# The sum over eight rows in a convolution: one strided sum per unit, or a tree of additions over four units

### What does this kernel compute?

```python
# first of the four layers; ctx is k and v, layernorm(x) is q; 16 heads of head_dim 8, L = 256
kv = jnp.einsum('bhil,bhjl->bijhl', k_, v_)
y = irfft(rfft(kv, n=2 * L) * rfft(ssm_kernel, n=2 * L))[..., :L]      # causal convolution along l
out = y + kv * D[None, None, None, :, None]
out = jnp.einsum('bijhl,bhil->bjhl', out, q_)                          # product with q, sum over i
x = x + jnp.tanh(g_xattn[0]) * out_as_rows
# then: a top-6 mixture of 64 experts, a WKV recurrence, a top-2 mixture of 8 experts,
# each on layernorm(x) and each added to x
...
```

### What does the change do?

Per unit, the strided sum over i goes. `prod` holds all eight units of a group instead of four. Per four units (two heads, two tiles) there are one addition of 1024 elements a partition (i and i + 4), one of 512, and two of 128 that write `oc`. The loop over groups is unrolled, and `prod` is guarded by the first additions of the group before.

```diff
@@ -134,7 +134,9 @@
         tz = sb("tz", [P, 2, HG, 2 * P], stack=a_stage)
         z = sb("z", [P, NT, HG, B * KW], stack=a_stage)
         qt = sb("qt", [P, NT, B, R], stack=a_stage)
-        prod = sb("prod", [P, 4, B * KW], stack=a_stage)
+        prod = sb("prod", [P, BLK, B * KW], stack=a_stage)
+        half_i = sb("half_i", [P, 2 * NT * B, KW // 2], stack=a_stage)
+        quarter_i = sb("quarter_i", [P, 2 * NT * B, KW // 4], stack=a_stage)
         oc = sb("oc", [P, NT, B, R], stack=a_stage)
         cr = sb("cr", [P, NT, B, R], stack=a_stage)
         qn = oc[:].rearrange("p t b r -> p (t b r)").rearrange("p (b c) -> p b c", b=B)
@@ -227,7 +229,7 @@
         qT_ps, qT_ok = sem("qT_ps"), sem("qT_ok")
         z_dve, z_pool, z0_pool = sem("z_dve"), sem("z_pool"), sem("z0_pool")
         conv_ps, oc_ok = sem("conv_ps"), sem("oc_ok")
-        prod_ok = sem("prod_ok")
+        prod_ok, half_ok, quarter_ok = sem("prod_ok"), sem("half_ok"), sem("quarter_ok")
         oT_ps, x1_ok = sem("oT_ps"), sem("x1_ok")
         ln_step, var_ok, rstd_ok, xn_ok = sem("ln_step"), sem("var_ok"), sem("rstd_ok"), sem("xn_ok")
         xT_ps, xT_ok, xT_hi_ok, xT_lo_ok = sem("xT_ps"), sem("xT_ok"), sem("xT_hi_ok"), sem("xT_lo_ok")
@@ -661,7 +663,7 @@
                     for t in range(NT):
                         conv(hg, h, t)
 
-            pe.wait_ge(oc_ok, BLK * NHG)
+            pe.wait_ge(oc_ok, NT * (HG // 2) * NHG)
             for b in range(B):
                 for t in range(NT):
                     mm = turn(M[b][:, t * P:(t + 1) * P], oc[:, t, b, :])
@@ -865,34 +867,59 @@
             dve.tensor_scalar(tdc[:], td, 80.0, None, ALU.min).then_inc(setup_dve, 1)
             dve.wait_ge(qT_ok, B)
 
-            def sum_rows(hg, k):
+            PAIRS = HG // 2
+
+            def slot(k):
                 h, t = k // NT, k % NT
-                dve.wait_ge(prod_ok, BLK * hg + (k + 1 + Y0))
-                dve.tensor_reduce(oc[:, t, :, bass.ds(hg * (HG * HD) + h * HD, HD)],
-                                  prod[:, k % 4, :].rearrange("p (b i j) -> p b j i", b=B, i=HD),
-                                  AX.X, ALU.add).then_inc(oc_ok, 1)
+                return NT * 2 * (h // 2) + 2 * t + h % 2
+
+            def first_halves(hg, m):
+                dve.wait_ge(prod_ok, BLK * hg + (2 * NT * (m + 1) + Y0))
+                if hg > 0 or m > 0:
+                    dve.wait_ge(quarter_ok, PAIRS * hg + m)
+                rows = prod[:, 2 * NT * m:2 * NT * (m + 1), :].rearrange("p u (b w) -> p (u b) w", b=B)
+                dve.tensor_tensor(half_i[:], rows[:, :, 0:KW // 2], rows[:, :, KW // 2:KW], ALU.add)\
+                    .then_inc(half_ok, 1)
+
+            def second_halves(hg, m):
+                dve.wait_ge(half_ok, PAIRS * hg + (m + 1))
+                if hg > 0 or m > 0:
+                    dve.wait_ge(oc_ok, NT * PAIRS * hg + NT * m)
+                dve.tensor_tensor(quarter_i[:], half_i[:, :, 0:KW // 4], half_i[:, :, KW // 4:KW // 2], ALU.add)\
+                    .then_inc(quarter_ok, 1)
+
+            def last_pair(hg, m, t):
+                dve.wait_ge(quarter_ok, PAIRS * hg + (m + 1))
+                rows = quarter_i[:, 2 * B * t:2 * B * (t + 1), :].rearrange("p (h b) w -> p h b w", h=2)
+                dst = oc[:, t, :, bass.ds(hg * (HG * HD) + 2 * m * HD, 2 * HD)].rearrange("p b (h j) -> p h b j", h=2)
+                dve.tensor_tensor(dst, rows[:, :, :, 0:HD], rows[:, :, :, HD:2 * HD], ALU.add).then_inc(oc_ok, 1)
 
             def step(hg, last):
                 for k in range(BLK):
                     h, t = k // NT, k % NT
                     dve.wait_ge(conv_ps, BLK * hg + (k + 1))
-                    if k >= 4:
-                        dve.wait_ge(oc_ok, BLK * hg + (k - 3))
+                    if hg > 0:
+                        dve.wait_ge(half_ok, PAIRS * (hg - 1) + h // 2 + 1)
                     q = qt[:, t, :, bass.ds(hg * (HG * HD) + h * HD, HD)]
-                    dve.tensor_tensor(prod[:, k % 4, :].rearrange("p (b i j) -> p b i j", b=B, i=HD),
+                    dve.tensor_tensor(prod[:, slot(k), :].rearrange("p (b i j) -> p b i j", b=B, i=HD),
                                       Y[k % Y0].rearrange("p (b i j) -> p b i j", b=B, i=HD),
                                       q.unsqueeze(3).to_broadcast([P, B, HD, HD]), ALU.mult)\
                         .then_inc(prod_ok, 1)
                     if t == NT - 1 and not last and h not in Z0_POOL:
                         z_of(hg + 1, h)
-                    if k > 0:
-                        sum_rows(hg, k - 1)
-                sum_rows(hg, BLK - 1)
-                dve.wait_ge(oc_ok, BLK * (hg + 1))
-
-            with dve.Fori(0, NHG - 1) as hg:
-                step(hg, False)
-            step(NHG - 1, True)
+                    if k == 4:
+                        first_halves(hg, 0)
+                    if k == 5:
+                        second_halves(hg, 0)
+                    if k >= 6:
+                        last_pair(hg, 0, k - 6)
+                first_halves(hg, 1)
+                second_halves(hg, 1)
+                for t in range(NT):
+                    last_pair(hg, 1, t)
+
+            for hg in range(NHG):
+                step(hg, hg == NHG - 1)
 
             def tile_of(b):
                 return dyn(xs, b)
```

### Where does the old version spend its time?

One profiled execution on the slowest core, in us unless ns is written; L12 is line 12 of the kernel. 1 busy time (PEld: TensorE's weight loads), 2 busy tenths in 40 slices (PEclk: granted clock), 3 DMA queues, 4 the chain that ended last, 5 costly groups with the idle time before them and its releaser, 6 DMA issues.

```text
span 407.5 us, 7732 instructions
## 1 busy us (share of the span) xinstructions
PE 367.5 (90%) x2320; PEld 328.4 (81%) x2320; DVE 280.1 (69%) x703; ACT 165.1 (41%) x361; POOL 203.2 (50%) x263
## 2 busy tenths in 40 slices
PE   0399988389999999999999999999799999999997
PEld 0253333379899998989999899989699999999997
DVE  3859999874756778686978878685844445544443
ACT  1193000023537371735345262837152553525522
POOL 1649779157674555455363646587423232232321
PEclk9979999759999999999999999999999999999999
DMA  6981100055000000000000005000000000000000
GB/s 192 402 371 51 51 0 2 0 222 236 3 2 0 2 2 0 0 0 0 0 0 0 0 0 178 6 0 2 13 2 14 1 13 1 12 13 0 13 11 16
DMA packets 6852, 18.66 MB, mean 46 GB/s; under 512 B 528, under 2 KB 4784, under 8 KB 6192
## 3 DMA queue, kind: packets, MB, share of 16 engines
q1 hardware_dynamic: 6832, 18.41, 12.2%
HBM read 17.34 MB, written 1.07 MB: 45 GB/s over the span
## 4 chain that ended last, share of the span: by engine, by line
PE 50%; DVE 19%; issue 14%; ACT 9%; POOL 4%; DMA 2%; DVEq 1%; POOLq 0%; ACTq 0%; SPq 0%
PE U L706 26%; PE DN L729 12%; PE HT L621 5%; DVE prod L882 3%; ACT L534 2%; DVE sb_ L1036 2%; POOL hw L379 2%; PE M L621 2%; DVE oc L871 2%; PE U L652 1%; PE U L650 1%; DMA xs<-in_x 1%; DVE mask L945 1%; ACT hT_hi L541 1%; POOL w_lo L414 1%
## 5 line engine op out<-in xcount | busy, mean ns | idle before, releaser
L379 POOL TENSOR_TENSOR hw<-av,g 128x384 f32<-128x384 f32 (+2 forms) x88 | 69.8, 793 | 122.8 <-DVE av L1002 52.3
L534 ACT ACTIVATE sil<-U 128x384 f32<-128x384 f32 (+2 forms) x88 | 40.8, 464 | 164.5 <-PE U L706 128.3
L1002 DVE TENSOR_TENSOR av<-sil,U 128x384 f32<-128x384 f32 (+2 forms) x88 | 45.6, 518 | 50.2 <-ACT sil L534 32.7
L729 PE MATMUL DN<-w_hi,hT_hi 128*128 128x256 f32 x248 | 69.8, 310 | 0.5 <-POOL w_lo L414 0.5
L729 PE MATMUL DN<-w_lo,hT_hi 128*128 128x256 f32 x248 | 62.5, 281 | 0.0
L1007 DVE TENSOR_TENSOR hT_lo<-HT,hT_hi 128x384 fp32r<-128x384 f32 (+1 forms) x88 | 46.4, 527 | 12.2 <-ACT hT_hi L541 12.0
L706 PE MATMUL U<-w_hi,xT_hi 128*128 128x384 f32 (+1 forms) x192 | 50.3, 344 | 0.0
L706 PE MATMUL U<-w_lo,xT_hi 128*128 128x384 f32 (+1 forms) x192 | 48.3, 333 | 0.0
L729 PEld LDWEIGHTS DN<-w_hi,hT_hi 128*128 128x128 f32 x248 | 46.8, 189 | 0.7 <-POOL w_lo L414 0.7
L729 PEld LDWEIGHTS DN<-w_lo,hT_hi 128*128 128x128 f32 x248 | 47.1, 190 | 0.0
L729 PE MATMUL DN<-w_hi,hT_lo 128*128 128x256 f32 x248 | 44.5, 284 | 2.2 <-DVE hT_lo L1007 2.2
(11 more groups left out here) (125 smaller groups left out, 665.0 us busy)
## 6 DMA issues: line engine op xcount, KB each, us to landing
w_raw<-in_w SPq DMA_DIRECT2D x4, 1600.0 KB, 15.9
w_raw<-in_w SPq DMA_DIRECT2D x4, 880.0 KB, 9.5
tz<-taps_with_d SPq DMA_DIRECT2D x4, 512.0 KB, 5.0
w_raw<-in_w SPq DMA_DIRECT2D x4, 384.0 KB, 4.7
cr<-in_ctx_rev SPq DMA_DIRECT2D x2, 512.0 KB, 5.7
xs<-in_x SPq DMA_DIRECT2D x2, 512.0 KB, 6.5
ct<-in_ctx_t SPq DMA_DIRECT2D x1, 1024.0 KB, 7.0
out_x<-xs SPq DMA_DIRECT2D x8, 128.0 KB, 1.7
```

The source lines that it names most:

```text
L379: pool.tensor_tensor(hw[:, par, 0:width].rearrange("p (e h) -> p e h", e=experts), av[:, 0:width].rearrange("p (e h) -> p e h", e=experts) ...
L534: act.activation(sil[:, 0:width], U[par][:, 0, 0:width], ACT.Silu).then_inc(sil_ok, 1)
L729: mm = pe.matmul(DN[:, 0:C], h[:, par, k * P:(k + 1) * P], w(low, c * KT + k), start=(c == 0 and i == 0), stop=(c == chunks - 1 and i == l ...
L1002: dve.tensor_tensor(av[:, 0:width], sil[:, 0:width], U[par][:, 1, 0:width], ALU.mult).then_inc(av_ok, 1)
```

### How long did it take before?

| | us |
| --- | --- |
| time, median of 3 runs (lowest to highest) | 408.6 (408.47 to 409.92) |
| span of the profiled execution | 407.5 |
| TensorE matmul busy | 367.5 (90%) |
| VectorE busy | 280.1 (69%) |
| GpSimd busy | 203.2 (50%) |
| the strided sum, 32 times, busy in all | 34.0 |

### What happened to the run time?

New time over old: 1.015, so slower.

The changed kernel takes 415.6 us (median of four runs: 413.6, 413.8, 417.5 and 417.6) against 408.6 before: a ratio of 1.015, 95% interval 1.010 to 1.020. It is slower. The profiled execution, one of the two faster ones, took 413.6 us, with a span of 411.9.

What follows compares the result with a forecast made beforehand. VectorE was taken to bound the convolution stage at 13.4 us a group; the tree cuts it to 9.8, so TensorE's 10.3 sets the pace. `oc` completes at 67.2 instead of 77.5, 10.3 us less: 398.2 us, range 395.0 to 401.5.

Steps and rivals of the forecast that it cites:

- VectorE sets the pace of the stage before: Convolution stage, kernel before: VectorE busy 12.78 of 13.4 us a group, while TensorE's matmuls need only 10.3.
- The tree costs VectorE 1.2 + 0.7 + 0.3 + 0.3 = 2.5 us per four units: Convolution stage: additions of 1024, 512, 128 and 128 elements replace four strided sums that took 4.3 us.
- The price per element: Tree additions: about 1.1 ns an element and a small fixed part, from plain product z, 512 elements in 687 ns.
- GpSimd needs 10.2 us a group and fits: Convolution stage: eight z at 1.04 us and one split of 1.89 fit narrowly; six later splits end near 67.
- TensorE then sets the pace: Convolution stage: 45 matmuls at 0.86 us end at 64.0; last product and 2.5 us tree tail follow; oc at 67.2.
- sparing half clock: After the convolution: shorter TensorE idling may spare some of the half clock seen afterwards; little was allowed for it.
- The strongest way to end not faster: Convolution tree: additions at 2.1 ns an element, VectorE stays the limit, about 409 us; within 0.5% 0.05, slower 0.02.

### Why was the prediction wrong?

The forecast was 398.2 us, between 395.0 and 401.5; the changed kernel took 415.6, and was slower than the one before (408.6).

The main cause: an addition whose two inputs both lie in SBUF and a GpSimd instruction that reads SBUF hold each other up, so that the second of them ends only after the first, and GpSimd is busy through most of this stage (13.7 of the 16 us from 38 to 54). Every addition of the tree is of that kind; the strided sum, with one input, was not. So the tree's 32 additions took 36.2 us in place of the 19.4 that they take with GpSimd's reading work (its z and splits of weights) left out, and the sums that they replace took 34.0. With that work left out the tree kernel took 397.4 us; the kernel with sums, treated alike, stayed at 408.3. With all of GpSimd's work back, but one input of every addition below the first level moved to PSUM, the tree kernel took 405.2 us.

The Trainium skill, "SBUF — State Buffer", section "Who interferes with whom", states this rule: a VectorE instruction with two SBUF inputs contends with a GpSimd instruction that reads SBUF, not with one that only writes. The Trainium skill, "SBUF — State Buffer", section "Summary: rules for kernel authors", adds that the one that comes second is blocked until the first has finished. The traces agree on each part: a 128-element addition lasted 1.95 us beside a split of weights and ended 0.14 us after it, against 0.28 alone; beside GpSimd's fills, which only write, it kept its own time; and with one of its inputs moved to PSUM it took 278 ns on average, with z and splits back.

Step by step:

- *VectorE sets the pace of the stage before, at 13.4 us a group.* Right: VectorE was busy nearly all of it, and with GpSimd's reading work left out the stage with strided sums, from the second product to the last write of `oc`, kept its length, 51.9 us against 52.0.
- *The tree costs VectorE 1.2 + 0.7 + 0.3 + 0.3 = 2.5 us per four units.* This is the step that failed, and by its setting, not its arithmetic. With GpSimd's reading work left out the additions take 1.22, 0.69 and twice 0.285, that is 2.5. In the changed kernel they average 1.66, 1.25 and twice 0.83: 4.6 us, more than the four sums' 4.3. The price per element was taken from the plain product z on VectorE at 5.2 us, when GpSimd was doing nothing. That row of a two-input instruction with GpSimd idle did not hold for two-input instructions beside GpSimd.
- *GpSimd needs 10.2 us a group and fits.* It was counted as an engine on its own, and that failed with the step above: its z rose from 1.04 to 1.25 us, and the six splits after its last z from 11.1 to 13.5 us in all. They ended at 76.8 us and not near 67, still before `oc` was complete at 81.3.
- *TensorE then sets the pace, and `oc` is complete at 67.2 us, 41.9 us after the mark of 25.3 us and 10.3 us earlier than before.* Right for a tree that nothing holds up: with GpSimd's reading work left out the stage took 41.9 us from the second product, where 52.0 were needed before, and TensorE never waited for a bank. In the changed kernel it took 57.3. Instead of sparing half clock, as the forecast thought possible, the change brought it into the stage, behind two of TensorE's long waits.
- *The strongest way to end not faster: additions at the strided sum's 2.1 ns an element, 3.9 us a tree, 409 us.* This rival came nearer to the tree's cost (4.6 us measured), but for the wrong reason: undisturbed, 1024 elements took 1.22 us, 1.2 ns an element. It also missed what a tree that is held up does at the end of a group, where it runs with no product in between: TensorE has filled its four banks, and waits 3.1, 3.3 and 5.1 us; before, its waits for banks came to 4.7 us in all.

The 5.3 us that the stage grew come, by the listed durations, from 1.6 us more of products and additions than of products and sums, 1.6 us more of VectorE waiting for TensorE (3.1 against 1.5), and the rest, 2.1 us, from less overlap between neighbouring instructions. Of the 3.1 us of waiting, 1.7 fall within 5 us of the ends of TensorE's waits of 3.1 and 5.1 us, after which it runs at half clock for some matmuls. The split is worked out from one trace of each kernel.

Two things stay open. The four runs of the changed kernel fall into two pairs 4 us apart (mean granted clock 0.975 and 0.967), and only one of the faster pair has a trace. In it TensorE fell to half clock after waits of 3.1 and 5.1 us and not after one of 3.3; whether it also fell there in the longer runs was not seen. The mean clock alone does not settle it: with GpSimd's reading work left out, executions at 0.974 and 0.991 took 397.8 and 397.4 us. And it was not tried what the kernel would take if the tree of a group's last four units were spread among the products of the next group.

### What carries over to other kernels?

Before a one-input VectorE instruction is replaced by two-input ones, look at what GpSimd does in the same stretch: with both inputs in SBUF, a small addition costs what is left of GpSimd's current instruction, here up to 1.9 us in place of 0.28 for 128 elements. On average the additions of 1024, 512 and 128 elements grew by 0.45, 0.56 and 0.54 us, so the number of such instructions counts more than their size. Keep one input in PSUM, or keep GpSimd from reading SBUF there. Price an instruction from a row taken while the other engines do what they will do beside it.

### What did the runs show of the hardware that was not expected?

- Where GpSimd had instructions queued, the two engines took turns one instruction at a time: two additions of 128 elements beside two splits of weights took 3.72 us together, where two take 0.49 undisturbed.
- GpSimd is held up too: a split of 1.89 us took 2.31 to 2.86 us when an addition was in its way.
- A strided `TENSOR_REDUCE` of 512 elements took 1.06 to 1.07 us with GpSimd at work or quiet, 2.1 ns an element, while the plain additions, undisturbed, took 1.22 us for 1024 elements and 0.69 for 512.
- Reading one input from PSUM cost an addition nothing that shows: 278 ns for 128 elements, against 285 with both in SBUF and GpSimd quiet.
